# Later own units and minima, and closing steps of one tensor operand, in a quantized 1x1 convolution

### Which function is being tuned?

```
# x: 16 x 64 x 256 x 256 f32, weight: 64 x 64 x 1 x 1
g  = group_norm(x, 32 groups, eps 1e-5)        # per batch and group of 2 channels
xc = clip(g, -8, 8)
s  = max(max(abs(xc)), 1e-8) / 127             # one maximum over ALL 16 batches
xq = clip(round(xc / s), -127, 127) * s
ws = max(mean(abs(w), per output channel), 1e-8)
wq = clip(round(w / ws), -1, 1) * ws
out = x + conv1x1(xq, wq)
```

### What does the change do?

Four things change. (1) The minimum of an own unit is taken after the next stream unit's maximum, no longer at once after its own maximum. (2) WHOLE's units come 10 stream units later (its last after unit 215, not 205). (3) CLOSED_LATE is 6, not 12, so the sums over own units, peaks and variances come 6 units later, and `own_affine` moves from the stream to behind the last maximum. (4) The steps over two columns become two `tensor_scalar` steps of one column each, whose other operand is a per-partition scalar; one wait closes each pair.

```diff
-CLOSED_LATE = 12
+CLOSED_LATE = 6
-WHOLE_FROM = 149
+WHOLE_FROM = 159
...
     reductions = []
+    owed = []
     for item in items:
-        reductions += [("max", item), ("min", item)] if item[0] == "own" else [("squares", item)]
+        if item[0] == "own":
+            reductions.append(("max", item))
+            owed.append(("min", item))
+        else:
+            reductions += [("squares", item)] + owed[:1]
+            owed = owed[1:]
+    assert not owed
...
-                    act.wait_ge(own_var_ready, 1)
+                    act.wait_ge(own_var_ready, OWN_BATCHES)
...
-                then(nc.vector.scalar_tensor_tensor(neg_means[:, OWN], neg_shift[:, :], 1.0 / FIRST_OF, neg_rest[:, :],
-                                                    ALU.mult, ALU.add))
-                then(nc.vector.tensor_tensor(shift_sq[:, :], neg_means[:, OWN], neg_shift[:, :], ALU.subtract))
-                then(nc.vector.tensor_tensor(shift_sq[:, :], shift_sq[:, :], shift_sq[:, :], ALU.mult))
+                each(neg_means, neg_shift, 1.0 / FIRST_OF, neg_rest, ALU.mult, ALU.add)
+                each(shift_sq, neg_means, neg_shift, None, ALU.subtract)
+                each(shift_sq, shift_sq, shift_sq, None, ALU.mult)
+
+            def each(to, a, b, c, *ops):
+
+                for t in range(OWN_BATCHES):
+                    one = slice(t, t + 1)
+                    b_of, c_of = (x if x is None or isinstance(x, float) else x[:, one] for x in (b, c))
+                    steps[0] += 1
+                    nc.vector.tensor_scalar(to[:, one], a[:, one], b_of, c_of, *ops).then_inc(vec_step, 1)
+                dve.wait_ge(vec_step, steps[0])
...
-                then(nc.vector.tensor_reduce(own_max[:, :], own_maxs[:, :, :], AX_X, ALU.max))
+                steps[0] += 1
+                nc.vector.tensor_reduce(own_max[:, :], own_maxs[:, :, :], AX_X, ALU.max).then_inc(vec_step, 1)
                 then(nc.vector.tensor_reduce(own_min[:, :], own_mins[:, :, :], AX_X, ALU.min))
-                then(nc.vector.tensor_tensor(own_max[:, :], own_max[:, :], neg_means[:, OWN], ALU.add))
-                then(nc.vector.scalar_tensor_tensor(own_min[:, :], own_min[:, :], -1.0, neg_means[:, OWN],
-                                                    ALU.mult, ALU.subtract))
-                then(nc.vector.tensor_tensor(own_max[:, :], own_max[:, :], own_min[:, :], ALU.max))
-                then(nc.vector.tensor_tensor(peaks[:, OWN], own_max[:, :], own_max[:, :], ALU.mult))
+                each(own_max, own_max, neg_means, None, ALU.add)
+                each(own_min, own_min, -1.0, neg_means, ALU.mult, ALU.subtract)
+                each(own_max, own_max, own_min, None, ALU.max)
+                each(peaks, own_max, own_max, None, ALU.mult)
...
-                nc.vector.tensor_tensor(var_eps[:, OWN], var_eps[:, OWN], shift_sq[:, :],
-                                        ALU.subtract).then_inc(own_var_ready, 1)
-                dve.wait_ge(own_var_ready, 1)
+                for t in range(OWN_BATCHES):
+                    nc.vector.tensor_scalar(var_eps[:, t:t + 1], var_eps[:, t:t + 1], shift_sq[:, t:t + 1], None,
+                                            ALU.subtract).then_inc(own_var_ready, 1)
+                dve.wait_ge(own_var_ready, OWN_BATCHES)
...
-                    if n == SOON + 6:
-                        own_affine()
...
+            own_affine()
             dve.wait_ge(row_turned, 1)
```

### What does the profiler show before the change?

The page is one execution under the profiler, slowest core; times in us unless marked ns, Lnnn a source line. Parts: engine busy times, 40 slices in busy tenths (PEclk is TensorE's granted clock), DMA queues, the critical chain, the costliest instruction groups (busy, mean ns, idle before and its releaser), DMA issues.

```text
span 951.8 us, 9587 instructions; the slowest of 8 cores (940.4 to 951.8 us)
## 1 busy us (share of the span) xinstructions
PE 636.5 (67%) x2185; PEld 365.5 (38%) x2185; DVE 766.9 (81%) x461; ACT 719.2 (76%) x1040; POOL 640.9 (67%) x527
## 2 busy tenths in 40 slices
PE   3776777777666766776776767776767676366650
PEld 2444544444444444444444444444444444100000
DVE  2888788778878877888777888897989889899980
ACT  2978788788778778777787787777788787688850
POOL 4888787787878877887777777777888887100000
PEclk9999999999999999999999999999999999755555
DMA  8999999999999999999999999999999989999998
GB/s 274 337 340 338 338 340 334 339 341 340 339 337 344 338 332 342 343 336 342 330 343 342 341 336 338 340 345 336 340 338 310 314 285 300 299 279 357 348 354 298
DMA packets 43989, 315.22 MB, mean 331 GB/s; under 512 B 5024, under 2 KB 5024, under 8 KB 6048
## 3 DMA queue, kind: packets, MB, share of 16 engines
q1 hardware_dynamic: 43776, 314.59, 98.2%
q10 hardware_dynamic: 160, 0.03, 0.0%
HBM read 281.05 MB, written 33.55 MB: 331 GB/s over the span
## 4 chain that ended last, share of the span: by engine, by line
SPq 54%; DMA 19%; DVE 12%; issue 5%; PE 3%; ACT 2%; POOL 1%; DVEq 0%; ACTq 0%; POOLq 0%
SPq L287 54%; DMA slots<-others 19%; DVE slots L547 8%; DVE levels L493 2%; PE product L579 2%; ACT slots L393 2%; POOL slots L343 1%; DVE levels L538 1%; DVE stats L511 1%; PE product L605 1%; ACT product L390 1%; SPq L279 0%; ACT levels L411 0%; DVEq L537 0%; PE product L595 0%
## 5 line engine op out<-in xcount | busy, mean ns | idle before, releaser
L343 POOL TENSOR_TENSOR slots<-slots 128x512 f32<-128x512 f32 x512 | 639.1, 1271 | 170.9 <-DMA slots<-others 133.9
L579 PE MATMUL product<-slots,levels 128*128 128x256 f32 x2048 | 569.5, 403 | 228.7 <-POOL slots L343 193.6
L493 DVE TENSOR_REDUCE levels<-slots 128x1 f32<-128x2048 f32 x224 | 510.7, 2284 | 141.7 <-ACT slots L393 140.4
L579 PEld LDWEIGHTS product<-slots,levels 128*128 128x128 f32 x2048 | 355.1, 192 | 442.8 <-issue 412.8
L393 ACT ACTIVATE slots<-slots,levels 128x2048 f32<-128x2048 f32 x224 | 448.6, 2003 | 21.3 <-ACT product L390 0.7
L390 ACT ACTIVATE product<-product 128x256 f32<-128x256 f32 x224 | 82.2, 367 | 143.9 <-PE product L579 142.7
L511 DVE TENSOR_REDUCE stats<-slots 128x1 f32<-128x2048 f32 x64 | 142.8, 2276 | 0.0
L411 ACT ACTIVATE levels<-slots,stats 128x1024 int16<-128x1024 f32 (+1 forms) x66 | 79.4, 1213 | 17.9 <-PE product L605 16.6
L605 PE MATMUL product<-levels,w_lhsT 128*128 128x512 bf16 x128 | 65.0, 608 | 36.4 <-DVE levels L538 36.3
L547 DVE SCALAR_TENSOR_TENSOR slots<-product,stats,slots 128x1024 f32<-128x1024 f32 (+1 forms) x66 | 82.0, 1243 | 0.7 <-PE product L605 0.6
L365 ACT ACTIVATE product<-slots,stats 128x2048 f32<-128x2048 f32 x32 | 62.5, 1954 | 0.5 <-ACT product L374 0.2
(11 more groups left out here) (64 smaller groups left out, 28.1 us busy)
## 6 DMA issues: line engine op xcount, KB each, us to landing
slots<-others SPq DMA_DIRECT2D x224, 1024.0 KB, 33.7
slots<-own SPq DMA_DIRECT2D x44, 1024.0 KB, 32.8
out<-slots SPq DMA_DIRECT2D x28, 1024.0 KB, 27.9
out<-slots SPq DMA_DIRECT2D x8, 512.0 KB, 12.0
slots<-weight ACTq DMA_DIRECT2D x2, 16.0 KB, 8.4
```

Source lines behind the costliest of these rows:

```text
L343: pool.tensor_tensor(folded[i % 2][:, to:to + ADDED], held(item)[:, a:a + ADDED], held(item)[:, b:b + ADDED], ALU.add).then_inc(pair_folde ...
L493: nc.vector.tensor_reduce(peaks[:, OWN_BATCHES + n:OWN_BATCHES + n + 1], held(item), AX_X, ALU.max).then_inc(reduced, 1)
L579: mm = pe.matmul(to, sums, folded[i % 2][:, at:at + FOLD], start=opens and at == 0, stop=closes and at + FOLD == PAIRS * ADDED)
```

### How fast was the old version?

| | |
|---|---|
| median of 3 runs | 960.55 us |
| the profiled execution's own time | 953.33 us |
| its span, slowest core (others) | 951.8 us (940.4 to 951.8) |
| PE, VectorE, ScalarE, GpSimd busy | 67%, 81%, 76%, 67% |
| DMA traffic | 315.22 MB, mean 331 GB/s |
| chain that ended last | SyncE's queue 54%, DMA of other batches' units 19%, VectorE 12% |
| last reduction of stage one ends | 820.7 us |
| granted TensorE clock of the slowest core | 0.921 |

### What happened to the run time?

About level: a run takes 0.41% less time than it did.

The changed kernel takes 955.38 us, the median of 6 runs (954.14 to 957.31), against 959.42 us before on the same chip (958.14 to 962.46). The ratio is 0.9959, 95% interval 0.9944 to 0.9974: 4.0 us less.

A forecast was written before the change was run, and what follows sets the result against it. The prediction took transfers to bound the kernel almost everywhere, except where six ring slots make loads wait for VectorE's maximum. Gains of 4.3 + 1 - 0.4, about 5 us, gave 955.5 us, between 948 and 962.

The forecast's parts named there:

- Ten loads fewer with a six-slot ring, 4.3 us: Loads after the last own units: starting the whole batch 10 units later spares ten slow loads, 10 x 0.43 = 4.3 us.
- The later minimum, 1 us: Own units' reductions: a later minimum frees the next unit's slot some 2.3 us sooner; 1 us gain while the ring is short.
- The means and peaks need 3.5 us as single columns: Small VectorE steps in the last seven units: if single columns escape the wait, means and peaks need about 3.5 us.
- no gain counted for it: Last seven units: steps packed there with 2.6 us over early columns, VectorE's end backlog hardly shrinks; no gain counted.
- The steps and the affine factors hold VectorE for about 12 us now: Kernel before: means, peaks and affine factors hold VectorE for about 12 us, the affine factors alone 4.8.
- Single columns don't wait for GpSimd: Small VectorE steps: assumed, as an if, that single-column steps escape the wait of about 1.1 us while GpSimd works.
- The rival: Last seven units: some 20 single columns wait 1.1 us each, last maximum 10 us later, about 968 us; slower given 0.12.
- 0.4 us for the affine factors behind the last maximum: Behind the last maximum: affine factors take about 1.4 us against 1.0 us waiting for the turned row; 0.4 us lost.
- The closing stage merely starts sooner: End of the kernel: the closing stage is again bound by transfers and merely starts sooner; the sum stays about 5 us.

### Why the total was right and the reasons were not

The kernel became 4.0 us faster (ratio 0.9959, 0.9944 to 0.9974), and the main cause is the single-column form of the small steps. With the two-column steps put back, and all else of the change kept, the kernel took 952.5 us against 952.9 of the kernel before (ratio 0.9998, 0.9983 to 1.0014), 2.8 to 3.6 us more than three kernels on the same chip that kept the single columns and undid some other part. Without the single columns, the rest of the change is worth nothing that could be measured. The single columns alone are not the whole, though: put into the kernel before and nothing else changed, they gave 1.6 us (0.9983, 0.9971 to 0.9995).

Point by point:

- **"Ten loads fewer with a six-slot ring, 4.3 us": this step failed.** The prediction took the pace of 18 loads (3.52 us each, against 3.09 when the transfers are full) for a property of the short ring. With the whole batch put back to unit 149 the ratio stayed 0.9954 (0.9937 to 0.9971). With it begun at unit 129, 38 loads ran through six slots at 3.11 us each, DMA share 0.99 to 1.00, and the ratio was again 0.9954. In this kernel six slots are enough for the full rate as long as VectorE does one maximum for each load. The 3.52 us were also those of the slowest core; the others had 3.22 to 3.45. The slow 18 loads of before were those in which VectorE also did the last own unit's two reductions, the means, the peaks, the own variances and the early columns, 10 us of them (the affine factors came when all 18 had been issued). Runs bear this out in part: with the whole batch put back to unit 149 and the closing left in the last six units, the same 18 loads took 3.16 us each on the mean core, with the closing put back to the last 12 as well 3.31, and in before 3.35.
- **"The later minimum, 1 us": not there by itself.** With the minimum at once the ratio was 0.9958 (0.9942 to 0.9974). With minimum and ring both undone it was 0.9987 (0.9974 to 1.0000), so the two may stand in for each other; the intervals don't settle it.
- **"The means and peaks need 3.5 us as single columns" was sized rightly (3.68 us), and "no gain counted for it" failed.** At the late places, means, peaks and own variances take 4.2 to 4.3 us as single columns and 7.4 us as pairs, on the mean of eight cores, and that difference of 3.1 to 3.2 us is found in the kernel's time (2.8 to 3.6 us on one chip). The argument was that packing the steps into the last seven units would use up what they save. But VectorE has a backlog there: in the changed kernel's slowest core its timeline from 800 us to the last maximum has no gap but 0.17 us behind a few steps. So each step holds back the maximum that frees a slot, and behind it the last loads and the closing stage. With the pairs the DMA engines stood idle for 5.7 of the 30 us from 800 to 830 us and the last maximum ended at 819.0 us, with single columns 1.9 to 2.2 us and 815.2 to 816.1 us (means of eight cores).
- **"The steps and the affine factors hold VectorE for about 12 us now": true of the slowest core alone.** Whether a two-column step waits depends on whether GpSimd is adding when it begins: of 12 such steps on each core of before, 2 to 7 took over 0.9 us, and the sum of means, peaks and affine factors was 6.0 to 11.9 us. The prediction read the core with the most.
- **Single columns don't wait for GpSimd: right.** None of the 1024 single-column steps in the traces of eight kernels took over 0.22 us; two-column steps took 0.15 to 0.17 us when they began in a gap of GpSimd and up to 1.26 us when they began during an addition. The rival, 968 us if they did wait, did not happen; its price was too high as well, as the changed kernel has 16 such steps in the last seven units, not some 20, about 18 us at 1.1 us each. The Trainium skill, "SBUF — State Buffer", section "Who interferes with whom", states the rule: a VectorE instruction with two SBUF inputs contends with a GpSimd instruction that reads SBUF, one with at most one SBUF input, outside the two-port modes, does not. The traces agree: the column given as a per-partition scalar did not make the step wait, and a pair step begun at 801.96 us, just behind a GpSimd addition begun at 801.92 us, took 1.25 us, the length of that addition (1.27).
- **"0.4 us for the affine factors behind the last maximum": right**, 0.33 us in the trace. Moving them alone gave a ratio of 0.9996 (0.9983 to 1.0010).
- **"The closing stage merely starts sooner": not what the traces show.** In the traces of the five kernels that close in the last 12 units, the time from the end of the last maximum to the end of the core is 130.0 to 130.9 us (means of eight cores); in the six that close in the last 6 it is 127.8 to 129.6. The last maximum itself ends at 813.3 to 817.0 us in the five, and at 815.2 to 816.1 in four of the six (819.0 with pairs, 823.5 in the profile of the changed kernel). What the late closing gives seems to lie behind the last maximum.

That 955.5 us was forecast and 955.38 measured is luck. The base had moved (959.42 us instead of 960.55), and the sum of 5 us came out near 4 because a term that isn't there (4.3 us) took the place of one that had been set to zero (about 3 us at the late places).

What stays open is the split of the rest. Single columns alone on the kernel before gave 1.6 us. That is what its trace shows them to save there: means, peaks and own variances took 6.07 us on the mean core of before and 4.44 us as single columns (one profile each). As pairs at the late places they took 7.41 us, so pairs are dearer there by 1.3 us, and the single columns are worth more. Beside single columns the late closing gives more: the kernel with the whole batch at unit 149 had 0.9954 (0.9937 to 0.9971) with the closing in the last 6 units and 0.9980 (0.9967 to 0.9993) in the last 12. The two intervals overlap a little. Why the late places, which give VectorE less room, should help by some 2 us, and why the stage behind the last maximum gets shorter, is not explained by any of these runs. The idle DMA time of the traces doesn't order the kernels as their times do: between 650 and 830 us it was 3.7 us on the mean core of the kernel with 0.9980 and 5.6 us in the one with 0.9958.

### What carries over to other kernels?

A slow pace of loads beside a short ring is no proof that the ring is too short: look at what else the engine that frees the slots does in that stretch, and move the short ring to a quiet stretch to see whether the pace goes with it. Look at all cores before you price a wait: the slowest core of one profile can be the one on which every collision happened. Small steps are cheap or dear by what they wait for, not by their size: here a two-element operation with two tensor operands took up to 1.26 us, one whole addition, when it began while GpSimd added, and 0.15 to 0.17 us otherwise; in single columns, with the second operand as a per-partition scalar, it never waited. Such a step counts in full where its engine has no idle time left before the last thing that everybody waits for.

### What did the runs show of the hardware?

- Not only steps with two tensor operands waited. A step with one tensor operand over two columns (the affine factor times a constant, L486 of before) took 1.06 to 1.24 us on the four cores of before where it began while GpSimd added, and 0.17 us on the four where it began in a gap of GpSimd. Core 3, then core 0:

```profile
806.98 1.24 DVE L486 TENSOR_SCALAR stats<-stats 128x2 f32<-128x2 f32 x1
804.36 5.05 POOL L343 TENSOR_TENSOR slots<-slots 128x512 f32<-128x512 f32 x4 [0.93 <-DMA slots<-others]
```

```profile
801.87 0.17 DVE L486 TENSOR_SCALAR stats<-stats 128x2 f32<-128x2 f32 x1
798.97 2.51 POOL L343 TENSOR_TENSOR slots<-slots 128x512 f32<-128x512 f32 x2 [0.48 <-DMA slots<-others]
802.60 2.50 POOL L343 TENSOR_TENSOR slots<-slots 128x512 f32<-128x512 f32 x2 [1.12 <-DMA slots<-others]
```

The single-column form took 0.20 to 0.22 us, also beside a busy GpSimd. The Trainium skill, "VectorE: DVE Perf Modes", section "Mode 2×_2P — use both read ports for one tensor", says that an instruction with one tensor operand from SBUF to SBUF may use both read ports when its outermost non-unit dimension is even, or odd and equal in source and destination. Two columns meet that, and the waits fit it; no run varied the number of columns of this step alone.
- In the first 20 us or so of the stores the DMA engines are busy and move less: 283 GB/s at share 1.02 on before's core 3 between 830 and 850 us, 348 GB/s at share 1.01 between 850 and 880 us. What lowers the rate is not shown.
